# Removing TensorE's filler products between two halves of the output projection in the steps of a state-space scan

## The edit

The function `keep_busy` and its call are removed; nothing takes their place. All else stays in its order.

```diff
-            def keep_busy(n):
-
-                for _ in range(n):
-                    nc.tensor.matmul(psP[0][:], ones[:], ip[:, 0, :], start=True, stop=True)
-
             pe.wait_ge(idle_set, 1)
...
                     reduce(U - 1, NP - 2)
                     reduce(U - 1, NP - 1)
                     out_proj(U - 1, 0)
-                    if f < STEPS:
-                        keep_busy(2)
                     out_proj(U - 1, 1)
                 if f < STEPS:
                     rms(f)
```

## What the kernel has to compute

```python
def mamba_block(x, ...):                       # x: (B, 320, 128), 4 layers
    xi, z = split(x @ ip_w.T)                  # 256 channels each
    xi = silu(causal_conv(xi, 4 taps) + cb)
    dt, Bm, Cm = split(xi @ xp_w.T, [8, 8 + 16])
    dt = softplus(dt @ dtp_w.T + dtp_b)
    dA = exp(dt[..., None] * A)                # 16 states per channel
    dBu = dt[..., None] * Bm[:, :, None, :] * xi[..., None]
    # h = dA_t * h + dBu_t ;  y_t = sum_s h[:, s] * C_t[s]
    y = (scan(dA, dBu, Cm) + xi * Dp) * silu(z)
    return y @ op_w.T
h = h + mamba_block(rmsnorm(h, norm_w[l]), ...)
```

## Where the time went without the edit

| | before |
| --- | --- |
| time, median of 3 runs | 440.69 us (438.89 to 443.37) |
| the profiled execution: its time, the span of its slowest core | 439.06 us, 437.2 us |
| all cores: span, mean granted TensorE clock | 433.9 to 437.2 us, 0.965 to 0.973 |
| busy, share of the span | PE 87%, VectorE 78%, GpSimd 68%, ScalarE 63% |
| one step, 73 to 115 us, 42.00 us: busy | PE 40.39, VectorE 40.30, GpSimd 41.23, ScalarE 29.48 us; granted clock 1.00 |
| next step, 115 to 157 us: busy | PE 39.50, VectorE 41.09, GpSimd 41.22, ScalarE 31.01 us; granted clock 1.00 |
| filler products (L632), whole span | 24 matmul instructions, 11.3 us busy |

### Profiler output for the unedited kernel

The page is one execution under the profiler, slowest core; times in us unless marked ns, Lnnn a source line. Parts: engine busy times, 40 slices in busy tenths (PEclk is TensorE's granted clock), DMA queues, the critical chain, the costliest instruction groups (busy, mean ns, idle before and its releaser), DMA issues. The chain is left out here.

```text
span 437.2 us, 5303 instructions; the slowest of 8 cores (433.9 to 437.2 us)
## 1 busy us (share of the span) xinstructions
PE 381.1 (87%) x1652; PEld 250.7 (57%) x1652; DVE 340.5 (78%) x372; ACT 273.6 (63%) x632; POOL 297.1 (68%) x192
## 2 busy tenths in 40 slices
PE   7706999999999999989989976996999989888696
PEld 3404565565565565555666664874566656556375
DVE  1149989999999999998999999963647666576814
ACT  4397398498489489489498587454564547325424
POOL 0266999999999999999999799661433344411210
PEclk9955999999999999999999999999899999999989
DMA  5699297199399496296185295003400000000000
GB/s 139 158 203 268 61 245 218 33 221 256 96 261 288 132 253 201 32 258 195 24 216 198 38 234 165 1 0 90 152 0 2 0 2 1 0 1 0 1 1 24
DMA packets 22355, 51.05 MB, mean 117 GB/s; under 512 B 3092, under 2 KB 11256, under 8 KB 22328
## 3 DMA queue, kind: packets, MB, share of 16 engines
q1 hardware_dynamic: 22328, 50.72, 44.3%
HBM read 50.13 MB, written 0.59 MB: 116 GB/s over the span
## 5 line engine op out<-in xcount | busy, mean ns | idle before, releaser
L282 POOL TENSOR_TENSOR hs<-hs,Cb 128x960 f32<-128x960 f32 (+1 forms) x96 | 180.6, 1908 | 15.9 <-DVE hs L548 11.6
L705 PE MATMUL psY<-hs,eye 128*128 128x320 f32 (+1 forms) x512 | 142.3, 428 | 0.6 <-POOL hs L282 0.6
L548 DVE TENSOR_TENSOR_SCAN hs<-dA,psB 128x960 f32<-128x960 f32 (+1 forms) x72 | 130.4, 1837 | 0.1
L705 PEld LDWEIGHTS psY<-hs,eye 128*128 128x128 f32 x512 | 98.0, 193 | 39.3 <-issue 4.8
L419 ACT ACTIVATE dA<-dt,A 128x319 f32<-128x319 f32 x184 | 85.7, 546 | 0.0
L528 DVE TENSOR_TENSOR psB<-Bb,psV 128x960 f32<-128x960 f32 (+1 forms) x72 | 70.0, 1001 | 15.4 <-DMA Bb<-bc_rows 15.1
L909 POOL TENSOR_TENSOR pr<-pr,rinv 128x512 f32<-128x512 f32 x32 | 33.3, 1042 | 47.7 <-DVE rinv L1378 47.6
L270 POOL TENSOR_TENSOR dB<-Bb,dtu 128x960 f32<-128x960 f32 x24 | 53.3, 2220 | 3.0 <-DMA Bb<-bc_rows 3.0
L548 DVE TENSOR_TENSOR_SCAN hs<-psB,dB 128x960 f32<-128x960 f32 x24 | 51.6, 2151 | 4.6 <-ACT psB L419 4.1
L1244 ACT ACTIVATE pr<-at_S,nmax 128x256 f32<-128x256 f32 x64 | 29.7, 473 | 19.5 <-DVE nmax L1372 19.5
L1384 DVE COPY prT<-at_T 128x512 f32<-128x512 f32 x32 | 22.0, 686 | 21.8 <-PE at_T L986 21.8
(11 more groups left out here) (183 smaller groups left out, 534.7 us busy)
## 6 DMA issues: line engine op xcount, KB each, us to landing
Bb<-bc_rows SPq DMA_DIRECT2D x40, 480.0 KB, 7.8
Cb<-bc_rows SPq DMA_DIRECT2D x30, 480.0 KB, 12.1
Cb<-bc_rows SPq DMA_DIRECT2D x10, 384.0 KB, 9.3
big<-in_cw SPq DMA_DIRECT2D x4, 512.0 KB, 8.5
Bb<-bc_rows SPq DMA_DIRECT2D x8, 160.0 KB, 9.4
wq<-in_wq SPq DMA_DIRECT2D x2, 512.0 KB, 10.6
wo<-in_wo SPq DMA_DIRECT2D x2, 512.0 KB, 12.1
Cb<-bc_rows SPq DMA_DIRECT2D x6, 160.0 KB, 14.3
```

The costliest lines, as they stand in the source:

```text
L282: nc.gpsimd.tensor_tensor(hs[:, r, 0:n, t0:], hs[:, r, 0:n, t0:], Cb[:, U % 2, n0:n0 + n, t0:], ALU.mult).then_inc(z_done, 1)
L548: nc.vector.tensor_tensor_scan(hs[:, (U * NP + i) % HRING, 0:n].rearrange("p n t -> p (n t)"), decays, drive, 0.0, ALU.mult, ALU.add).then ...
L705: last = nc.tensor.matmul(psY[:, t0:T], eye[:], hs[:, (U * NP + i) % HRING, m, t0:], start=False, stop=(n0 + m == NS - 1))
```

## Timing with the edit

Change in run time: +1.2%.

Without the filler products the kernel takes 443.83 us (median of 13 runs, 442.92 to 444.48); the kernel before, timed beside it, takes 438.75 us (437.52 to 443.37, and one execution of 499.05, which the ratio leaves out). The ratio is 1.0117, with an interval of 1.0100 to 1.0133: slower by 1.2%.

The account below looks back on a forecast made before the run. It held that TensorE does not bound the six steps, VectorE and GpSimd being as busy: 11.3 us less TensorE work, 0 to 0.4 us less on the path, hence 440.4 us, range 437.4 to 444.0 us.

Parts of the forecast that it names:

- nothing is won on the path: Output projection between steps: second half done almost 1.9 us sooner, ScalarE's square no sooner; 0 to 0.4 us less.
- that the clock would stay: Gap before the sum over ones, grown from 0.73 to about 2.6 us: clock stays at 1.00, as after 252-256 us.
- The row against it: Kernel before: after the sparse stretch at 264 to 272 us the granted clock stood at 0.50 for 272 to 274 us.
- TensorE does not bound the steps: Six changed steps: over 73 to 115 us VectorE busy 40.30 of 42.00 us, GpSimd 41.23, beside TensorE's 40.39.
- the rival: Granted clock falls, each of six steps losing 2 us: about 452 us; chance of slower by over 1% 0.09.

## Review

### Why the prediction was wrong

**The cause.** The kernel became 1.2% slower (443.83 us against 438.75) because TensorE's granted clock fell from 2.4 to 1.2 GHz in most of the transitions between steps, and its sums so came late to a gate of VectorE ahead of which it had only 0.36 us to spare. The removed products had filled a gap: it grew from 0.73 to 2.46 us, after which the clock was at 0.50 for some 3.4 us (40 of 48 transitions, none before). TensorE came 1.7 us late, VectorE waited 1.27 us (on some cores in part at the gate and in part at the normalisation before it), and a step took 34.0 us instead of 32.6. With the same fillers put at another place in the gap no clock fell, and the median span of the cores was that of the kernel before, 435.8 us. With the fillers kept and 1.6 us of other products added at full clock the gate waited 1.20 us, and the median span was 440.8 us. Both halves of the cause are so shown: that the clock falls when the gap is left empty, and that a late TensorE costs the time. Why one such gap brings a fall and the next does not stays open.

**Right: nothing is won on the path.** The forecast was that the second half of the projection can end 1.9 us sooner, but that ScalarE's square, its reader, begins no sooner, so that 0 to 0.4 us are won and TensorE's gap grows to about 2.6 us. The gap measured 2.46 us and the square did not move (104.35 us before, 104.57 after, in steps that began 0.2 us apart). The 0.4 us can be seen too, once: on the one core whose clock held in the fourth and fifth steps, the fifth took 32.03 us in place of 32.49.

**The step that failed: that the clock would stay.** The prediction named the fall of the clock as the strongest way to slower and put it aside on one row: a gap of 2.67 us at 252.84 to 255.50 us, after which the clock stood at 1.00. That row was read on core 7 alone. The same gap was on all eight cores of the same trace, and on cores 2 and 6 the clock fell. Core 2 of the kernel before:

```profile
252.00:254.00 2.00, 0.38 (x2) 1.00 0.96 184
254.00:256.00 2.00, 2.00 (x8) 0.69 1.13 199
256.00:258.00 2.00, 2.00 (x6) 0.50 0.89 106
```

The row against it, 0.50 at 272 to 274 us, was put down to a sparse stretch of 8 us; on core 7 that fall, too, came right after one gap of 2.25 us (271.33 us). A gap behind which two of eight cores fell is not safe. And with one gap of about 2.5 us in each of six transitions on eight cores, even that share would have let some cores fall; the metric takes the slowest core.

**The step that was not taken: TensorE's slack.** The prediction held that TensorE does not bound the steps, since VectorE (40.30 of 42.00 us) and GpSimd (41.23) were as busy. But TensorE was at 40.39, without a pause from the sum over ones to its last product for the first gate, and its sums ended 0.36 us ahead of VectorE's need. An engine that is never waited for can still be 0.36 us from being waited for; the row that says so is the end of its last product beside the start of its reader, and it was not read.

**The size of the rival.** It was priced at 2 us in each of six steps, 452 us. Measured from gate to gate on core 3, the slowest after: 5.6 us in all. A fall costs 3.4 us at half speed, 1.7 us of work, less the slack; that is 1.4 us in three of the steps. In the fourth, VectorE's second gate already waited 0.7 us before (step of 33.85 us), so that only 0.15 us were added; in the fifth it was 1.24 us: 3 x 1.4 + 0.15 + 1.24 = 5.59 us. A fall in the sixth transition added nothing (core 1 after: 236.34 to 268.69 = 32.35 us, against 32.33 before).

### What to carry to other kernels

Before removing idle-looking work from TensorE, measure the gap it leaves and look at what every core's clock does after gaps of that length, not at one core's: here 0.73 and 1.58 us never cost the clock, some 2.4 us did in five cases of six. Then read how long before its reader each late product ends; a fall hurts by what exceeds that slack (1.7 us less 0.36 here). And try half of the filler: one product a step kept the clock at 1.00 at every transition, and the median span of the cores at 435.0 us, that of the kernel before.

### What the runs showed of the hardware

- The same gap has no fixed outcome. On cores that run the same program, gaps of 2.4 to 2.5 us (three of the 48 were 1.9 to 2.3 us) had a fall in 40 transitions and none in 8. Gaps of 1.8 to 2.1 us, with VectorE's gate one piece later, had one in 15 of 34. Gaps of 1.72 us, with a sum over states moved ahead of them, had one in 6 of 24. Gaps of 1.58 us and less, with one filler product, had none in 48, and the gap of 2.67 us late in the kernel before had one in 2 of 8. The Trainium skill, TensorE: Matmul & The Clock Gate, section Part 1: The HAM clock gate, says that the gate's watch runs freely and does not begin with the kernel, so that the number of slow products changes from run to run. The 4 to 6 falls on each of the eight cores fit that; no run here shows the watch itself.
- The same section of the Trainium skill says that the clock has two states, 1.2 and 2.4 GHz. On the cores read here the trace agrees (0.50 and 1.00 alone); the 0.81 named with the result is a third value. So a mean such as 0.65 over 2 us is a change within the stretch. The products agree: the six of 3.19 us stand against 1.78 us, and the sixteen behind them take 4.47 us in both kernels.
- The fall has no fixed place behind the gap. On core 3 TensorE had begun the sum over ones at 105.12 us and the clock fell at 105.98; on core 2, in the third transition, it fell at 137.74 us, 0.4 us ahead of the sum at 138.16; on core 7, in the fourth, 1.4 us behind it (173.93, 175.30). The products that pay are those behind the gap, not those that made it.
- The falls of one core are not separate draws. Wherever two neighbouring transitions of the kernel without fillers had one, they began 34.13 to 34.14 us apart (core 3 after: 71.84, 105.98, 140.11, 174.25, 208.38 us), beside steps of 34.0 us.
